# Local attention with probabilities normalised before they are turned, and values as the stationary operand

### What is the reference?

```python
def local_attention(q, k, v):
    b, h, n, d = q.shape
    w = n // WINDOW
    bq = q.reshape(b, h, w, WINDOW, d) * QK_SCALE
    ...
    bk, bv = (look_around(bk), look_around(bv))      # 128 keys for each window
    ...
    sim = jnp.einsum('bhwid,bhwjd->bhwij', bq, bk)
    sim = jnp.where(mask, -jnp.finfo(sim.dtype).max, sim)
    attn = jax.nn.softmax(sim, axis=-1)
    out = jnp.einsum('bhwij,bhwjd->bhwid', attn, bv)
    return out.reshape(b, h, n, d)

def _layer(x, wqkv, qs, ksc, wo, lg, lb, w1, b1, w2, b2):
    ...
    o = local_attention(q, k, v)
    o = o.transpose(0, 2, 1, 3).reshape(b, n, INNER)
    x = x + o @ wo
    ...
```

### Which lines change?

The exponentials now also accumulate the sum of each row (`accum_out`). VectorE takes the reciprocals of these sums and multiplies the 128x512 probabilities by them before TensorE turns them. In the values product the values are the stationary operand and the turned probabilities the moving one (64 columns instead of 96), so that the result is channel by token and is copied by ScalarE straight to `oT`; the column of ones beside the values, VectorE's multiplication of the outputs, the turn of the outputs and the pipeline's stage `o` are gone. Both halves of the heads share one bank of R. In the causal stage, the four turned outputs take their banks from the rings S, T and M instead of a ring of their own.

```diff
-VN = 96
-VW = (LHEADS - 1) * (LHD + 1) + VN + 1
+VW = LHEADS * LHD
...
-        self.X = Ring(sem, "causal_turned" + s, one[0:4])
+        self.X = [self.S, self.S, self.T, self.M]
...
# TensorE
-                            for i in range(TILES + 3):
-                                r, u, o = i - 1, i - 2, i - 3
+                            for i in range(TILES + 2):
+                                r, u = i - 1, i - 2
...
-                                if 0 <= o < TILES:
-                                    pe.wait_ge(*st.R.emptied(("B o", l, o, 1)))
-                                    turn(st, ("B oT", l, o), lambda n: st.o8[:, n * P:(n + 1) * P], ring=st.U)
...
                                     for e in range(2):
-                                        pe.wait_ge(*st.R.emptied(("B s", l, u, e)))
+                                        pe.wait_ge(*st.scaled.done((l, 2 * u + e)))
                                         turn(st, ("B p", l, u, e), lambda n: st.probs[:, e, n * P:(n + 1) * P], ring=st.R)
...
+                                    reuse(st.R)
+                                    bank = st.R.take(("B o", l, u))
                                     for e in range(2):
-                                        reuse(st.R)
-                                        bank = st.R.take(("B o", l, u, e))
                                         pe.wait_ge(*st.R.emptied(("B p", l, u, e)))
-                                        for n in range(4):
-                                            h = 2 * n + e
-                                            for win, v in enumerate((st.vmix, st.vnat)):
-                                                last = nc.tensor.matmul(
-                                                    bank[win * WIN:(win + 1) * WIN, n * VN:(n + 1) * VN],
-                                                    st.probsT[:, e, n * P + win * WIN:n * P + (win + 1) * WIN],
-                                                    v[:, u, h * (LHD + 1):h * (LHD + 1) + VN], start=True, stop=True)
-                                        last.then_inc(st.R.fill(("B o", l, u, e)), 1)
+                                    for n in range(PAIRS):
+                                        for win, v in enumerate((st.vmix, st.vnat)):
+                                            q0 = n * P + win * WIN
+                                            for e in range(2):
+                                                h = 2 * n + e
+                                                last = nc.tensor.matmul(bank[e * LHD:(e + 1) * LHD, q0:q0 + WIN], v[:, u, h * LHD:(h + 1) * LHD],
+                                                                        st.probsT[:, e, q0:q0 + WIN], start=True, stop=True)
+                                    last.then_inc(st.R.fill(("B o", l, u)), 1)
...
# ScalarE
                                         last = nc.scalar.activation(st.probs[:, e, n * P:(n + 1) * P], st.R.bank(key)[:, n * P:(n + 1) * P],
-                                                                    ACT.Exp, bias=st.nm[:, e, n:n + 1])
+                                                                    ACT.Exp, bias=st.nm[:, e, n:n + 1], accum_out=st.psums[:, e, n:n + 1])
...
-                                if 0 <= o < TILES:
-                                    key = ("B oT", l, o)
-                                    act.wait_ge(*st.U.filled(key))
-                                    nc.scalar.activation(st.oT[:, :, o * P:(o + 1) * P], st.U.bank(key).rearrange("p (n k) -> p n k", n=PAIRS),
-                                                         ACT.Copy).then_inc(st.U.empty(key), 1)
...
                                 yield ("B p", l, i)
+                                if 0 <= u < TILES:
+                                    key = ("B o", l, u)
+                                    act.wait_ge(*st.R.filled(key))
+                                    nc.scalar.activation(st.oT[:, :, u * P:(u + 1) * P], st.R.bank(key).rearrange("p (n k) -> p n k", n=PAIRS),
+                                                         ACT.Copy).then_inc(st.R.empty(key), 1)
                                 yield ("B o", l, i)
...
# VectorE
-                        link(v.memset(st.vmix[0:WIN, 0, :], 0.0))
-                        v.memset(st.vnat_heads[:, :, :, LHD:LHD + 1], 1.0)
-                        v.memset(st.vmix_heads[:, :, :, LHD:LHD + 1], 1.0).then_inc(st.ones.sem, 1)
+                        v.memset(st.vmix[0:WIN, 0, :], 0.0).then_inc(st.first_values.sem, 1)
...
+                            def scale(e):
+                                probs_e = st.probs[:, e, :].rearrange("p (h k) -> p h k", h=4)
+                                dve.wait_ge(*st.R.emptied(("B s", l, u, e)))
+                                link(v.reciprocal(st.rden[:, e, :], st.psums[:, e, :]))
+                                v.tensor_tensor(probs_e, probs_e, st.rden[:, e, :, None].broadcast_to([P, 4, P]), ALU.mult
+                                                ).then_inc(st.scaled.sem, 1)
...
                                     rotate(i, 0)
+                                if 0 <= u < TILES:
+                                    scale(0)
                                 yield ("B tk", l, i)
                                 if i < TILES:
                                     rotate(i, 1)
                                     dve.wait_ge(*st.Q.emptied(("B qk", l, i, 1)))
                                     v.tensor_tensor(st.t1[i % 2][:, 1], st.t1[i % 2][:, 1], st.t2[:, 1], ALU.add
                                                     ).then_inc(st.second_added.sem, 1)
+                                if 0 <= u < TILES:
+                                    scale(1)
                                 yield ("B p", l, i)
-                                if 0 <= u < TILES:
-                                    if u:
-                                        dve.wait_ge(*st.U.filled(("B oT", l, u - 1)))
-                                    for e in range(2):
-                                        key = ("B o", l, u, e)
-                                        src = made(key, st.R)[:, 0:4 * VN].rearrange("p (h d) -> p h d", h=4)
-                                        link(v.reciprocal(st.rden[:, e, 0:4], src[:, :, LHD]))
-                                        v.tensor_tensor(st.o8.rearrange("p (h a d) -> p a h d", a=2, h=4)[:, e],
-                                                        src[:, :, 0:LHD], st.rden[:, e, 0:4, None].broadcast_to([P, 4, LHD]),
-                                                        ALU.mult).then_inc(st.R.empty(key), 1)
```

More of the change, by code:

```diff
@@ L205, in __init__ @@
         self.vmix = part(kz + qz + vz, TILES, VW)
-        n = LHEADS * (LHD + 1)
-        self.vnat_heads = self.vnat[:, :, 0:n].rearrange("p t (h d) -> p t h d", h=LHEADS)
-        self.vmix_heads = self.vmix[:, :, 0:n].rearrange("p t (h d) -> p t h d", h=LHEADS)
         at = kz + qz + 2 * vz
@@ L212, in __init__ @@
         self.t2 = normal[:]
-        self.o8 = self.QT[:]
         self.gl = self.probs[:]
@@ L252, in __init__ @@
         self.rden = sb("rden" + s, [P, 2, 4])
+        self.psums = sb("psums" + s, [P, 2, 4])
         banks = psum("ps" + s)
@@ L284, in __init__ @@
         self.cleared = marks("cleared", ["B", "D"])
-        self.ones = marks("ones", ["B"])
+        self.first_values = marks("first_values", ["B"])
         self.squares = marks("squares", [(l, t, j) for l, t in LT for j in range(2)])
         self.sums = marks("sums", [(l, t, j) for l, t in LT for j in range(2)])
+        self.scaled = marks("scaled", [(l, u) for l in range(LAYERS) for u in range(2 * TILES)])
         self.norms = marks("norms", [(l, t, j) for l, t in LT for j in range(2)])
@@ L415, in _ @@
                 for st in streams:
-                    for values in (st.vnat, st.vmix):
-                        v.memset(values[:, :, LHEADS * (LHD + 1):], 0.0)
                     v.memset(st.probsT[:], 0.0)
@@ L959, in stream_program @@
                         for t in range(TILES):
-                            reuse(st.X)
-                            bank = st.X.take(("D ot", t))
+                            ring = st.X[t]
+                            reuse(ring)
+                            bank = ring.take(("D ot", t))
                             for g in range(GROUPS):
                                 last = nc.tensor.transpose(bank[:, g * P:(g + 1) * P], st.oD[:, g, t * P:(t + 1) * P], ident)
-                            last.then_inc(st.X.fill(("D ot", t)), 1)
+                            last.then_inc(ring.fill(("D ot", t)), 1)
                         yield "D ot"
                         for t in range(TILES):
-                            pe.wait_ge(*st.X.emptied(("D ot", t)))
+                            pe.wait_ge(*st.X[t].emptied(("D ot", t)))
                         turn(st, "D on", lambda t: st.oN[:, t])
@@ L1044, in stream_program @@
                             yield ("B y", l)
```

(19 more changed lines are left out.)

### Where does the old version spend its time?

How to read it: one execution, slowest core, us unless ns; L and a number is a source line. 1 busy time by engine, 2 the same in 40 slices (tenths; PEclk the granted TensorE clock), 3 DMA queues, 4 the chain that set the end, 5 groups by cost and what they waited for, 6 DMA issues and landing times. The chain is left out here.

```text
span 1368.2 us, 22565 instructions
## 1 busy us (share of the span) xinstructions
PE 1032.3 (75%) x7903; PEld 653.5 (48%) x7903; DVE 771.0 (56%) x2293; ACT 517.0 (38%) x1443; POOL 444.4 (32%) x607
## 2 busy tenths in 40 slices
PE   4886888698777879933886878788876879951884
PEld 2553565367444433431653556356543423341884
DVE  6877843882544691353877853683454692262443
ACT  2643653455311006501752563465211105610452
POOL 4006511650312003355005521650231103442774
PEclk9998999998987888955998999998988798965998
DMA  5001000210001000024000100300001000022123
GB/s 195 2 2 26 22 10 8 86 25 2 18 0 62 1 0 1 7 96 171 1 2 16 33 9 1 93 17 10 11 8 62 1 1 1 2 93 75 51 54 118
DMA packets 25154, 47.59 MB, mean 35 GB/s; under 512 B 6205, under 2 KB 16449, under 8 KB 23632
## 3 DMA queue, kind: packets, MB, share of 16 engines
q1 hardware_dynamic: 22768, 41.89, 9.8%
q0 software_dynamic: 2272, 4.24, 1.0%
HBM read 31.72 MB, written 7.38 MB: 29 GB/s over the span
## 5 line engine op out<-in xcount | busy, mean ns | idle before, releaser
L637 PE MATMUL ps<-place,hT 128*128 128x512 f32 x224 | 125.6, 689 | 26.6 <-DVE normal L1349 24.6
L1632 POOL TENSOR_SCALAR small<-mv 128x4 f32<-128x4 f32 x32 | 7.3, 228 | 339.9 <-DVE mv L1228 339.9
L1679 POOL TENSOR_TENSOR rn<-rn,mhalf 128x8 f32<-128x8 f32 x64 | 112.0, 1750 | 5.3
L1034 ACT ACTIVATE probs<-probs,nm 128x77 f32<-128x77 f32 x256 | 88.5, 347 | 60.1 <-DVE nm L1320 59.7
L628 PE MATMUL ps<-cs,probs 128*77 128x128 f32 (+1 forms) x512 | 81.1, 296 | 30.0 <-ACT probs L1062 19.4
L1516 DVE TENSOR_REDUCE region<-ps 128x2 f32<-128x768 f32 (+3 forms) x88 | 92.0, 1121 | 11.8 <-PE ps L913 11.8
L628 PEld LDWEIGHTS ps<-cs,probs 128*77 128x77 f32 (+1 forms) x512 | 66.3, 157 | 57.6 <-ACT probs L1062 24.5
L1183 ACT ACTIVATE probs<-ps 128x1024 f32<-128x1024 f32 (+3 forms) x44 | 28.4, 706 | 141.3 <-PE ps L936 141.3
L637 PEld LDWEIGHTS ps<-place,hT 128*128 128x128 f32 x224 | 43.2, 216 | 79.9 <-DVE normal L1349 44.7
L1528 DVE COPY region<-ps 64x512 f32<-64x512 f32 x32 | 22.0, 688 | 97.4 <-PE ps L949 96.9
L936 PE MATMUL ps<-region 32*128 32x128 f32 (+3 forms) x512 | 74.6, 521 | 2.8 <-DVE region L1518 2.8
(11 more groups left out here) (266 smaller groups left out, 2445.9 us busy)
## 6 DMA issues: line engine op xcount, KB each, us to landing
region<-region SPq DMA_DIRECT2D x56, 130.0 KB, 2.3
place<-weights SPq DMA_DIRECT2D x4, 1668.0 KB, 11.3
region<-down_in SPq DMA_DIRECT2D x2, 2064.0 KB, 7.7
place<-constants SPq DMA_DIRECT2D x2, 2048.0 KB, 7.7
place<-up_in SPq DMA_DIRECT2D x2, 2048.0 KB, 7.9
region<-rows SPq DMA_DIRECT2D x39, 65.0 KB, 1.8
region<-routed SPq DMA_DIRECT2D x8, 256.0 KB, 5.0
wt<-weights SPq DMA_DIRECT2D x2, 640.0 KB, 6.2
```

The costliest lines, as they stand in the source:

```text
L637: last = nc.tensor.matmul(bank[0:rows, 0:cols], lhsT, rhs, start=(i == 0), stop=(i == len(terms) - 1))
L1034: last = nc.scalar.activation(row, row, ACT.Exp, bias=st.nm[:, i % 2, n:n + 1], accum_out=st.sums_of[:, t % 2, 4 * g + n:4 * g + n + 1])
L1679: g.tensor_tensor(rn, rn, mhalf[:, 0:8], ALU.pow).then_inc(st.norms.sem, 1)
```

### What were the times without the change?

| what | value |
|---|---|
| median of three runs | 1368.32 us (1366.28 to 1368.96) |
| the profiled execution, its own time | 1369.92 us |
| span of the profile | 1368.2 us |
| busy over the span | PE 75%, VectorE (DVE) 56%, ScalarE (ACT) 38%, GpSimd (POOL) 32% |
| two local layers of the first round, 135 to 200 us | PE 51.57 of 65 us, DVE 43.85, ACT 40.07; granted clock 0.97 |
| 262 to 344 us (the second layer) | PE 69.97 of 82 us, DVE 48.98, ACT 46.24; granted clock 0.92 |
| 284 to 304 us (one full iteration) | PE 17.68 of 20 us, DVE 16.04, ACT 13.21, POOL 10.47; clock 1.00 |
| 304 to 324 us (the iteration `i` = 4 and the start of 5) | PE 16.55 of 20 us, DVE 8.53, ACT 11.38, POOL 0; clock 0.91 |
| DVE reciprocals L1391, 128x4 | 178 ns each |
| DVE multiplication of outputs L1392, 128x256 | 424 ns each |
| PE turn of one tile's output (L628, from QT), four matmuls | 0.66 us |
| ACT copy of turned output L1072 | 597 ns each |

### What did the forecast say?

A serial loop, which VectorE's scalings join, was taken to pace the two full iterations, ScalarE the last two; 5.3 + 4.6 + 0.5 - 0.8 = 9.6 us per layer, four times 38, taken as 33 to 34: 1402 us, range 1384 to 1415.

### What happened to the run time?

New time over old: 1.0343, so slower.

| | before | after |
|---|---|---|
| median | 1367.66 us (four runs, 1366.28 to 1368.96) | 1415.10 us (four runs, 1412.55 to 1415.72) |
| span of the profile | 1368.2 us | 1413.7 us |
| mean granted clock of TensorE | 0.871 | 0.851 |
| busy over the span | PE 1032.3 us, DVE 771.0, ACT 517.0 | PE 1025.8 us, DVE 783.7, ACT 546.1 |
| the four passes of the loop, summed | 263.3 us | 312.1 us |

The changed kernel is slower: the ratio is 1.0343, with a 95% interval from 1.0326 to 1.0361. VectorE has only 12.7 us more to do in the whole program and TensorE 6.5 us less, yet the four passes of the loop (from the first maxima to the output projection's first matmul) take 48.8 us more.

A forecast was written before the change was run, and what follows sets the result against it.

The forecast's parts named there:

- Direction and bottleneck: In each layer's two full iterations, the scalings put VectorE into the serial loop; kernel slower, chance 0.92.
- The price of a scaling: On VectorE, four per iteration between the rotations, each about 0.85 us: reciprocal and link 0.2, 128x512 operation 0.65.
- From the last scaling to the next maxima: In a full iteration: last turn 0.6 us, values product about 2.6 instead of 2.87, then 3.6 as before.
- The full iterations: Two per layer, paced by the serial loop: 5.3 us more in one, about 4.6 in the one before.
- the sum of the rows: All four iterations' terms: 9.6 us more per layer, four times 38 us.
- The last two iterations: ScalarE sets the pace: sums +1.7 us, last scaling +1.1, against copy 2.0, product 0.3, tail 1.3; +0.5 and -0.8.
- The row sums: ScalarE's exponentials in the last two iterations: 0.37 us each with sums instead of 0.26, 1.7 us more for 16.
- The discount: Whole kernel: 38 us lowered to 33 to 34, for cheaper products, fewer memsets and removed turns.
- The way to the other side: Saved output multiplications (2.5 us) and turns pay for scalings hidden in VectorE's gaps: 1 to 2 us won per layer, 1363 us.

### Why was the prediction right, and where its sum was too small?

**The main cause.** The scalings of the probabilities on VectorE stand on the serial way from the exponentials to the values product. With the four scalings per iteration left out, and all else as in the changed kernel (so without normalisation), the time was 1367.1 us; with them it is 1415.1, against 1367.7 before the change. In the profiles they add 61 us to the loop (its four passes take 251.1 us without them and 312.1 with them). Two mechanisms make this. One is the wait itself: VectorE does its queue in order, with rotations between the scalings, so the last probabilities of a full iteration (one of the two per pass in which rotations and scalings meet) are ready 4.4 us after the last exponentials. The other is TensorE's clock, which went to its lower level (0.5) behind those waits: when matmuls of no use were put into the waits, the clock in the loop rose from 0.80 to between 0.95 and 0.98, the loop's passes lost 23.6 us, and the whole kernel fell from 1415.1 to 1396.2 us. TensorE's busy time says the same: for the same matmuls it was 190.8 us over the four passes without scalings and 219.6 us with them.

**Direction and bottleneck: right.** The forecast said that VectorE, which had been beside the way to the values product, would become part of it, and that this would happen in the two iterations of each pass in which rotations and scalings meet. The timeline of one such iteration shows it: TensorE waited 2.64 and 2.30 us for the scaling, and the last scaling ended 15.73 us after the iteration's first maxima started, where 15.96 had been forecast (303.7 against 287.74).

**The price of a scaling: right.** Forecast 0.85 us; measured, from the reciprocal's start to the next operation, 320.08 to 320.90, 0.82 us. The multiplication alone took 0.69 us. By the Trainium skill (VectorE: DVE Perf Modes, the section on the TRN2 errata), the fp32 addition of two tensors with N elements per partition takes (N + 151) / 0.96 ns, which for 512 is 691 ns; the trace agrees, with 0.69 us for the rotation's addition and for this multiplication.

**From the last scaling to the next maxima: mis-sized, and this is the term that failed.** This is the turn of the last probabilities, the values product, and the products and scores up to the next reduction. Forecast 6.8 us (0.6 for the turn, 2.6 for the product, 3.6 for the rest), measured 8.6. All of it had been taken from rows before the change, where the clock in this iteration was 1.00. With the clock held up by the added matmuls the same stretch took 6.2 us, with 2.08 us for the product: the new form is cheaper than was forecast, but the lower clock behind the waits costs 2.4 us in this stretch. The Trainium skill (TensorE: Matmul & The Clock Gate, Part 1) says that "the default state is throttled, and activity releases the throttle"; the trace agrees, as the clock was 0.54 over the seven us behind the wait and 1.00 over the iteration when the waits were filled.

**The full iterations.** Forecast +4.6 and +5.3 us, measured +5.5 and +6.7. With the clock held up by the added matmuls they were +3.6 and +4.5 (23.69 and 21.97 us against 20.09 and 17.49 before the change). So the sum priced each of these iterations, at an unchanged clock, about 1 us too high, and left the lower clock out. The two errors have opposite signs: with the clock held up the loop took 25.2 us more than before the change, where the sum of the rows had 38. That the forecast came as close as it did is in part luck.

**The last two iterations** (scores to output without rotations). Forecast +0.5 and -0.8, measured +1.7 and -1.7 as a mean of the passes. Each was missed by about 1 us, in opposite directions, so that the sum is nothing, against a forecast of -0.3. The row sums were put at 0.37 us per exponential and took 0.34; leaving them out shortened the loop by 11.4 us in four passes, all in these iterations. The missing turn and copy of the output are the gain on the other side: without scalings and sums these pieces took 12.65 and 9.91 us instead of the 14.73 and 13.50 before the change.

**The discount: wrong.** The rows gave 38 us for the four passes; 4 to 5 us were then taken off for cheaper products, fewer memsets and missing turns, without a row behind them. The cheaper products were already in the sum. The loop added 48.8 us, and the parts outside the loop gave back 3.3 in the profiled execution, no more than their own variation (1101.6 to 1115.2 us over the runs). The measured time of 1415.1 us lies at the very edge of the stated range, whose upper end was 1415.

**The way to the other side** was that the saved output multiplications and turns pay for scalings hidden in VectorE's gaps. The saving is real: the new values product and the missing turn alone, without normalisation, brought the kernel to 1349.9 us, 18.9 below the kernel it was timed beside. But the gaps of VectorE lie behind the scores (it waited 7.4 us for them), not where the scalings must be done.

**What stays open.** With the scalings moved ahead of the rotations and the waits filled the kernel still took 1387.6 us, 20 more than before; 13.7 of them are in the loop. The sums (about 10 us in the loop), the scalings' own time on the way and a clock of 0.90 to 0.95 are left in it; how it splits between them was not measured in that arrangement. Scalings on another engine were not tried.

### What carries over to other kernels?

An operation that moves from behind a product to ahead of it changes from one that an engine can do whenever it is free to one that the product waits for; price it by what stands ahead of it in its engine's queue, not by its duration or by the engine's busy share. Where such a move makes TensorE wait some us in each turn of a loop, price the matmuls behind the wait at the lower clock too: here two waits of 2.6 and 2.3 us took the values product from 2.08 to 3.68 us. In an in-order queue, put what others wait for ahead of what nobody waits for yet, but look at when its own input is ready: here that order was worth 9 us by the whole time (16 in the loop), and with the clock held up it brought the last scaling forward by 1.85 us where 2.6 us had been put off, as the exponentials of one scaling were not yet done.

### What did the runs show of the hardware that was not expected?

- Matmuls that compute nothing made a complete kernel 18.9 us faster (1415.1 to 1396.2 us), because TensorE's clock in the loop stayed at 0.95 to 0.98 instead of 0.80 to 0.82.
- At full clock the values product of 64 matmuls takes 2.08 us with 64 moving columns, against 2.87 us with 96; at the lower clock the same 64-column product took 3.68 us.
- Parts of the program that the edits do not touch took between 1101.6 and 1115.2 us in the profiled executions. A cost of a few us inside the loop is better read from the loop than from the whole time.
